# GpSimd reads out every state of a selective scan, and the sums over states become accumulating DMAs

## The chip, the core and the metric

The kernel runs on one core of a Trainium2 chip. A core has five engines, each with an instruction queue of its own that it works through in order: TensorE (PE, with its weight loads shown as PEld), VectorE (DVE), ScalarE (ACT), GpSimd (POOL) and SyncE (SP, which here only issues DMAs). They meet through semaphores. The metric is device time in microseconds (us) from start to end of one execution, lower is better.

## What is computed

One layer of a mixing network on `x` of shape (2, 128, 64, 256). A normalised copy of `x` goes through a Mamba block: for each of 128 sequences of 128 time steps, with 512 channels and 16 states,

```python
dt = softplus(dt_raw @ W_dt.T + b_dt)
# per time step, for every channel d and state s
dA = exp(dt[..., None] * A)
h  = h * dA + dt[..., None] * B[:, None, :] * u[..., None]
y  = einsum('bds,bs->bd', h, C)          # read-out: sum over the 16 states of h * C
y  = (y + u * D) * silu(z)
```

and then an output projection and a LayerNorm. The result, added to `x`, is normalised again and goes through eight dense experts of three 256 x 256 layers each, weighted by a softmax router, and is added once more.

## The kernel before

**Tiling.** The 128 partitions hold channels, so 512 channels are `DC` = 4 chunks. The columns `G` = 512 are 4 sequences of 128 time steps. There are `NG` = 32 groups of four sequences. A state tile `hbuf[s % 2]` is 128 x 2048, worked in two halves of 128 x 1024.

**Stages.** Every engine runs the same `body(k, ...)` for k = -1 to 33, and each call works on four groups at once: it projects group k + 1, scans group k, mixes out group k - 1 and runs the experts of group k - 2. In a body a loop over the 16 states `s` sets the order of everything; the steps of the other three groups are hung into it by hand at fixed values of `s`. One such body is called a stage below.

**The scan, per state and half.** TensorE broadcasts row s of B over the partitions into the bank `b_ps` with a one-hot matmul (L246). VectorE multiplies it with `dtu` into `dbu_ps` ("drive", L712). ScalarE has computed `da` = exp(dt A) (L474). VectorE runs the recurrence over time (`tensor_tensor_scan`, L722) into `hbuf`.

**The read-out, per state.** TensorE broadcasts row s of C into `c_ps` (L254). For odd states VectorE multiplies `hbuf` by `c_ps` in place (`read_out`, L731), between a drive and a scan. For even states ScalarE copies `c_ps` to `c_s` in SBUF (L565) and GpSimd multiplies (L853). For all states GpSimd adds the product to `yacc` (L861). The semaphore `y_added` of that addition frees the state buffer: the scan of state s + 2 waits for it.

**Other steps on these queues.** GpSimd also gates `yacc` with `zs` (L873), adds the bias and residual rows (L878, L882, L885), finishes softplus (L891, L895) and computes the scales of three LayerNorms (L833 to L840). VectorE also runs the convolution's taps (L697, states 1 to 4), weighs one expert half per state (L679), splits the projected B and C rows into a high and a low part (`low_rows`, L736, state 7), compensates softplus (L740, state 9), does the router's softmax (states 12 and 13) and multiplies `dt` by `u` (L768, state 15). SP issues, per stage, the load of the residual (L226), of the next `x` (L229) and the store of the output (L233).

Of the kernel before, what the change touches and what calls it, by code (L numbers as in the profile page):

```python
# [20 lines left out]
F32 = mybir.dt.float32  # L21
# [3 lines left out]
P = 128  # L25
NB, T, NN, DM = 2, 128, 64, 256
DI, DS, TAPS, RANK = 512, 16, 4, 16
NE = 8
# [4 lines left out]
G = TILES * T  # L33
# [18 lines left out]
def build(nc, x, w_in, w_out, w_x, w_dt, wr, w1, w2, wo, bo, vecs, rows, sel, ident, out):  # L52
    ctx = ExitStack()
    with ctx:
# [6 lines left out]
        def sem(name):  # L61
# [8 lines left out]
        c_s = sb("c_s", [P, G])  # L70
# [8 lines left out]
        a_neg = sb("a_neg", [P, DC, DS])  # L79
# [31 lines left out]
        b_ps = ps("b_ps", [P, G])  # L111
        c_ps = ps("c_ps", [P, G])
# [12 lines left out]
        b_ready, c_ready, exp_done, dbu_done, scan_done, hc_done, y_added = map(  # L125
            sem, ["b_ready", "c_ready", "exp_done", "dbu_done", "scan_done", "hc_done", "y_added"])
        c_copied, hp_done = map(sem, ["c_copied", "hp_done"])
# [70 lines left out]
        def _(sp):  # L198
# [20 lines left out]
            def body(k, par, project=False, scan=False, mix=False, experts=False):  # L219
                if mix:  # L220
                    f = k - 1
                    if not first(k, 2):
                        sp.wait_ge(t_ready, f)
                    if not first(k, 3):
                        sp.wait_ge(stored, 16 * (f - 1))
                    sp.dma_start(tiled(t_acc[1 - par]), x_rows(xv, f)).then_inc(res_loaded, 16)  # L226
                if project and not (isinstance(k, int) and k == NG - 2):
                    sp.wait_ge(xt_ps, 2 * (k + 2))
                    sp.dma_start(tiled(x_in), x_rows(xv, k + 2)).then_inc(x_loaded, 16)  # L229
                if experts:  # L230
                    q = k - 2
                    sp.wait_ge(y_done, 2 * NE * (q + 1))
                    sp.dma_start(x_rows(ov, q), tiled(t_acc[par])).then_inc(stored, 16)  # L233
# [6 lines left out]
        def _(pe):  # L240
            def broadcast_b(k, par, s):
                if s == 0:
                    pe.wait_ge(rows_ready, k + 1)
                if not (first(k, 1) and s == 0):
                    pe.wait_ge(dbu_done, 2 * (DS * k + s))
                pe.matmul(b_ps[:, :], sel_r[:, s:s + 1].to_broadcast([P, P]), rows_r[par][:, :],  # L246
                          start=True, stop=True).then_inc(b_ready, 1)

            def broadcast_c(k, par, s):
                if s % 2 == 1:  # L250
                    pe.wait_ge(c_copied, DS // 2 * k + (s + 1) // 2)
                elif not (first(k, 1) and s == 0):
                    pe.wait_ge(hc_done, DS * k + s)
# [63 lines left out]
            def body(k, par, project=False, scan=False, mix=False, experts=False):  # L317
# [101 lines left out]
                for s in range(DS):  # L419
# [3 lines left out]
                    if scan:  # L423
                        broadcast_c(k, par, s)
# [553 lines left out]
```

## Time and profile before

| what | value |
|---|---|
| median of 3 runs | 5409.7 us (5408.42 to 5411.77) |
| the profiled execution | 5409.4 us |
| its span, first to last instruction | 5407.6 us |
| VectorE busy | 4976.4 us, 92% of the span |
| GpSimd busy | 4545.4 us, 84% |
| TensorE busy | 4335.9 us, 80% |
| ScalarE busy | 3672.7 us, 68% |
| DMA | 62.88 MB, 12 GB/s on average |

The page gives an engine's busy time as the time in which an instruction was executing on it. Neighbouring instructions overlap somewhat, so a price is best taken from start to start. A line such as L861 is a line of the kernel's source; the tile names follow it as out<-in. An arrow <- before an engine names what ended an idle time.

### The profile page before, as it was taken

The numbers are of one execution on the slowest core, as the hardware profiler recorded it, in microseconds if no ns is written. First come the engines' busy times: TensorE is split into PE (matmuls) and PEld (weight loads), VectorE is DVE, ScalarE is ACT, GpSimd is POOL, SyncE is SP. The second block draws the span as 40 slices with busy tenths as digits, with TensorE's granted clock in tenths as the row PEclk, the third lists the DMA queues.
The fourth block names the chain that finished last, engine by engine and source line by source line (L and its number), as shares of the span: only waits on it lengthen the run. The fifth ranks groups of instructions, "written<-read, shape, count | busy, mean of one in ns | idle before, by whom it ended". The sixth has DMA issues, their size and how long they took to land.

```text
span 5407.6 us, 52096 instructions
## 1 busy us (share of the span) xinstructions
PE 4335.9 (80%) x13696; PEld 2519.0 (47%) x13696; DVE 4976.4 (92%) x3754; ACT 3672.7 (68%) x6658; POOL 4545.4 (84%) x2232
## 2 busy tenths in 40 slices
PE   3358888888888788888888888788888888888789
PEld 1124444444444444544444444444444454445455
DVE  4999999999999999999999999999999999999961
ACT  4566766777666777676777676777676677676653
POOL 3888888988888998888998888898888998888960
PEclk6579999999999999999999999999999999999999
DMA  2000000000000000000000000000000000000000
GB/s 80 4 8 0 12 12 13 12 13 4 8 13 12 13 12 8 5 12 13 12 13 8 4 13 12 13 12 8 5 12 13 12 13 8 4 12 8 8 8 8
DMA packets 31160, 62.88 MB, mean 12 GB/s; under 512 B 5152, under 2 KB 5424, under 8 KB 30320
## 3 DMA queue, kind: packets, MB, share of 16 engines
q1 hardware_dynamic: 30832, 59.09, 3.3%
q8 instruction: 135, 2.21, 0.2%
q14 instruction: 193, 1.58, 0.1%
HBM read 42.31 MB, written 16.78 MB: 11 GB/s over the span
## 4 chain that ended last, share of the span: by engine, by line
POOL 24%; DVE 24%; issue 24%; PE 16%; ACT 11%; DVEq 1%; POOLq 0%; SPq 0%; ACTq 0%; DMA 0%
POOL yacc L861 12%; DVE hbuf L722 11%; POOL hbuf L853 10%; DVE dbu_ps L712 7%; PE f_ps L259 6%; DVE dtu L697 3%; ACT da L474 3%; PE r_ps L312 3%; PE r_ps L301 2%; PE f_ps L293 2%; ACT dtu L602 1%; DVE dtu L768 1%; PE b_ps L246 1%; ACT h L514 1%; ACT o_n L506 1%
## 5 line engine op out<-in xcount | busy, mean ns | idle before, releaser
L861 POOL TENSOR_TENSOR yacc<-yacc,hbuf 128x1024 f32<-128x1024 f32 x1024 | 2531.8, 2479 | 401.4 <-DVE hbuf L731 345.4
L722 DVE TENSOR_TENSOR_SCAN hbuf<-da,dbu_ps 128x1024 f32<-128x1024 f32 x1024 | 2338.0, 2283 | 59.4 <-ACT da L474 3.7
L474 ACT ACTIVATE da<-dt,a_neg 128x508 f32<-128x508 f32 x2048 | 1348.2, 710 | 16.3 <-issue 9.8
L853 POOL TENSOR_TENSOR hbuf<-hbuf,c_s 128x1024 f32<-128x1024 f32 x512 | 1211.5, 2366 | 149.5 <-ACT c_s L565 149.5
L712 DVE TENSOR_TENSOR dbu_ps<-dtu,b_ps 128x1024 f32<-128x1024 f32 x1024 | 1251.9, 1223 | 89.8 <-PE b_ps L246 69.0
L514 ACT ACTIVATE h<-f_ps,bn 128x512 f32<-128x512 f32 x1024 | 789.6, 771 | 722.4 <-PE f_ps L259 722.0
L293 PE MATMUL f_ps<-wo_s,h 128*128 128x256 f32 x4096 | 1057.6, 387 | 0.9 <-ACT h L514 0.9
L259 PE MATMUL f_ps<-h,w_s 128*128 128x512 f32 x2048 | 1038.6, 633 | 0.0
L259 PE MATMUL f_ps<-t_t,w_s 128*128 128x512 f32 x2048 | 955.7, 598 | 0.0
L293 PEld LDWEIGHTS f_ps<-wo_s,h 128*128 128x128 f32 x4096 | 752.7, 194 | 165.3 <-issue 71.8
L312 PE MATMUL r_ps<-x_t,w_in_s 128*128 128x512 f32 x1024 | 563.0, 677 | 188.6 <-DVE dtu L697 174.4
L731 DVE TENSOR_TENSOR hbuf<-hbuf,c_ps 128x1024 f32<-128x1024 f32 x512 | 621.9, 1215 | 45.2 <-PE c_ps L254 44.4
L254 PE MATMUL c_ps<-rows_r,sel_r 128*128 128x512 f32 x512 | 397.7, 777 | 244.1 <-DVE hbuf L731 244.1
L259 PEld LDWEIGHTS f_ps<-h,w_s 128*128 128x128 f32 x2048 | 406.5, 208 | 391.3 <-issue 378.4
L259 PEld LDWEIGHTS f_ps<-t_t,w_s 128*128 128x128 f32 x2048 | 388.7, 191 | 377.4 <-issue 365.5
L246 PE MATMUL b_ps<-rows_r,sel_r 128*128 128x512 f32 x512 | 283.8, 554 | 332.6 <-DVE dbu_ps L712 331.5
L679 DVE SCALAR_TENSOR_TENSOR t_acc<-f_ps,wgt,t_acc 128x512 f32<-128x512 f32 x512 | 373.2, 729 | 153.8 <-PE f_ps L294 153.8
L545 ACT ACTIVATE dtu<-r_ps,vec 128x512 f32<-128x512 f32 x128 | 88.0, 687 | 605.4 <-PE r_ps L312 605.4
L294 PE MATMUL f_ps<-bo_s,sel_r 128*128 128x256 f32 x1024 | 489.3, 478 | 0.0
L312 PEld LDWEIGHTS r_ps<-x_t,w_in_s 128*128 128x128 f32 x1024 | 199.2, 206 | 430.2 <-DVE dtu L697 223.0
L246 PEld LDWEIGHTS b_ps<-rows_r,sel_r 128*128 128x128 f32 x512 | 102.8, 201 | 540.5 <-DVE dbu_ps L712 512.1
L697 DVE SCALAR_TENSOR_TENSOR dtu<-r_ps,vec,dtu 128x508 f32<-128x508 f32 (+2 forms) x384 | 280.1, 729 | 28.7 <-ACT dtu L545 25.4
(90 smaller groups left out, 4275.6 us busy)
## 6 DMA issues: line engine op xcount, KB each, us to landing
x_in<-in_x SPq DMA_DIRECT2D x32, 512.0 KB, 3.4
t_acc<-in_x SPq DMA_DIRECT2D x32, 512.0 KB, 3.5
out_y<-t_acc SPq DMA_DIRECT2D x32, 512.0 KB, 2.7
w_s<-in_w SPq DMA_DIRECT2D x2, 2048.0 KB, 10.0
wo_s<-in_wo SPq DMA_DIRECT2D x1, 2048.0 KB, 16.6
w_in_s<-in_w_in SPq DMA_DIRECT2D x1, 1024.0 KB
w_out_s<-in_w_out SPq DMA_DIRECT2D x1, 512.0 KB
row<-in_rows SPq DMA_DIRECT2D x1, 260.0 KB
```

The source lines that it names most:

```text
L259: mm = pe.matmul(bank[:, :], w[:, e, c, half * P:(half + 1) * P], act[:, c, :], start=(c == 0), stop=(c == KC - 1))
L293: pe.matmul(out, h2[:, c, tile * P:(tile + 1) * P], wo_s[:, e, c, :], start=(c == 0), stop=False)
L294: mm = pe.matmul(out, sel_r[:, e:e + 1].to_broadcast([P, P]), bo_s[:, :], start=False, stop=True)
L312: mm = pe.matmul(bank, w_in_s[:, c, col:col + P], xt[:, c, :], start=(c == 0), stop=(c == KC - 1))
L474: ins = act.activation(by_time(da[s % 2][:, d, :], 1), by_time(dt[par][:, d, :], 1), ACT.Exp, scale=a_neg[:, d, s:s + 1])
L514: act.activation(h[:, half, :], bank(half)[:, :], ACT.Relu, scale=bn[:, layer, 0, e, half:half + 1], bias=bn[:, layer, 1, e, half:half + 1 ...
L697: dve.scalar_tensor_tensor(out=uv[:, :, back:T], in0=bank[:, :, 0:T - back], scalar=vec[:, col:col + 1], in1=uv[:, :, back:T], op0=ALU.mul ...
L712: dve.tensor_tensor(dbu_ps[:, :, :], dtu[par][:, part, :], spread(b_ps, part), ALU.mult).then_inc(dbu_done, 1)
L722: dve.tensor_tensor_scan(hf, df, dbu_ps[:, :, :].rearrange("p c t -> p (c t)"), 0.0, ALU.mult, ALU.add).then_inc(scan_done, 1)
L731: dve.tensor_tensor(hh, hh, spread(c_ps, two(half)), ALU.mult).then_inc(hc_done, 1)
L853: pool.tensor_tensor(h, h, c, ALU.mult).then_inc(hp_done, 1)
L861: pool.tensor_tensor(y, y, h, ALU.add).then_inc(y_added, 1)
```

## The change

All products of states with C are moved to GpSimd. The additions into `yacc` leave GpSimd's arithmetic: each becomes a DMA that GpSimd issues, which adds `hbuf` to `yacc` in SBUF (`accum_op=ALU.add`), one per state and half; a semaphore per half, `y_moved`, counts their landing in place of `y_added`. GpSimd issues the addition of one half behind the product of the next half (`may_add`, `product`, `add`). C is no longer broadcast by TensorE: ScalarE copies the 32 rows of B and C to `bc_row`, SP stores the C rows to memory (`c_hbm`), and loads each row to all 128 partitions into one of two buffers `c_s`. The freed PSUM bank becomes a second `b_ps`. `a_neg` shares the storage of `vec`. The diff, cut to its core:

```diff
-        c_s = sb("c_s", [P, G])
+        c_s = [sb(f"c_s{i}", [P, G]) for i in range(2)]
+        bc_row = sb("bc_row", [2 * DS, G])
+        c_hbm = nc.dram_tensor("c_hbm", (2, DS, G), F32, kind="Internal").ap()
-        b_ps = ps("b_ps", [P, G])
-        c_ps = ps("c_ps", [P, G])
+        b_ps = [ps(f"b_ps{i}", [P, G]) for i in range(2)]
...
```

On SP, whose body becomes a loop over `s`:

```diff
+                def load_c(g, side, s):
+                    if not (first(g, 1) and s < 2):
+                        sp.wait_ge(hp_done, 2 * (DS * g + s - 1))
+                    sp.dma_start(c_s[s % 2][:, :], c_hbm[side, s:s + 1, :].to_broadcast([P, G])
+                                 ).then_inc(c_loaded[s % 2], 16)
+                for s in range(DS):
+                    if scan and s < DS - 1:
+                        load_c(k, par, s + 1)
+                    if mix and s == 1:
...
+                        sp.dma_start(tiled(t_acc[1 - par]), x_rows(xv, f)).then_inc(res_loaded, 16)
+                    if s == 2 and project and not (isinstance(k, int) and k == NG - 2):
...
+                    if project and s == 7:
+                        sp.wait_ge(c_row, p + 1)
+                        sp.dma_start(c_hbm[1 - par, :, :], bc_row[DS:2 * DS, :]).then_inc(c_stored, 16)
+                    if project and s == DS - 1:
+                        sp.wait_ge(c_stored, 16 * (p + 1))
+                        load_c(k + 1, 1 - par, 0)
+                    if experts and s == DS - 1:
+                        sp.wait_ge(y_done, 2 * NE * (q + 1))
...
```

On TensorE `broadcast_c` is removed, and `broadcast_b` waits for one state less:

```diff
-                if not (first(k, 1) and s == 0):
-                    pe.wait_ge(dbu_done, 2 * (DS * k + s))
+                if not (first(k, 1) and s < 2):
+                    pe.wait_ge(dbu_done, 2 * (DS * k + s - 1))
...
```

On ScalarE `copy_c` is removed, and state 6 copies the rows:

```diff
+                        if not first(k, 0):
+                            act.wait_ge(c_stored, 16 * p)
+                        act.copy(bc_row[:, :], r_ps[0:2 * DS, :]).then_inc(c_row, 1)
...
```

On VectorE `read_out` is removed; in `step` and in `low_rows`:

```diff
-                        dve.wait_ge(y_added, 2 * i - 3 + half)
+                        dve.wait_ge(y_moved[half], 16 * (i - 1))
+                    dve.wait_ge(c_row, p + 1)
...
```

On GpSimd `gather` is replaced:

```diff
+                def product(g, s, half):
+                    i, h = DS * g + s, hbuf[s % 2][:, two(half), :]
+                    if half == 0:
+                        pool.wait_ge(c_loaded[s % 2], 8 * DS * g + 16 * (s // 2 + 1))
+                    pool.wait_ge(scan_done, 2 * i + 1 + half)
+                    c = c_s[s % 2][:, :].unsqueeze(1).to_broadcast([P, 2, G])
+                    pool.tensor_tensor(h, h, c, ALU.mult).then_inc(hp_done, 1)
+                def may_add(g, s, half):
+                    i = DS * g + s
+                    pool.wait_ge(hp_done, 2 * i + 1 + half)
+                    if s == 0 and half == 0:
+                        pool.wait_ge(skip_ready, g + 1)
+                    if s > 0:
+                        pool.wait_ge(y_moved[half], 16 * i)
+                def add(into, s, half):
+                    y, h = into[:, two(half), :], hbuf[s % 2][:, two(half), :]
+                    pool.dma_start(y, h, accum_op=ALU.add).then_inc(y_moved[half], 16)
...
+                    if scan and s > 0:
+                        may_add(k, s - 1, 0)
+                        product(k, s - 1, 1)
+                        add(yacc[par], s - 1, 0)
...
-                    if scan:
-                        gather(k, yacc[par], s, 0)
+                    if scan and s > 0:
+                        may_add(k, s - 1, 1)
+                        product(k, s, 0)
+                        add(yacc[par], s - 1, 1)
```

## Rows read from the trace of the kernel before

**Rows 1.** Page, part 1: busy us, share of the span and instructions by engine

```profile
PE 4335.9 (80%) x13696; PEld 2519.0 (47%) x13696; DVE 4976.4 (92%) x3754; ACT 3672.7 (68%) x6658; POOL 4545.4 (84%) x2232
```

**Rows 2.** Windows, two stages: us, busy PE PEld DVE ACT POOL, PEclk, DMA, GB/s

```profile
553.00:714.00 161.00, 135.33 (x428) 78.61 (x427) 154.75 (x118) 114.26 (x209) 141.86 (x69) 0.94 0.03 10
...
4861.00:5023.00 162.00, 133.73 (x428) 78.23 (x428) 155.10 (x119) 114.49 (x209) 142.88 (x70) 0.94 0.02 7
```

**Rows 3.** By tile (`hbuf`, `yacc`): ns min/median/max, first and last start in us

```profile
L722 DVE TENSOR_TENSOR_SCAN hbuf<-da,dbu_ps x1024: 2272/2286/2290, 90.6 to 5224.3; 128x1024 f32<-128x1024 f32 x171
...
L861 POOL TENSOR_TENSOR yacc<-yacc,hbuf x1024: 2337/2359/4427, 96.5 to 5228.4; 128x1024 f32<-128x1024 f32 x171
...
L740 DVE SCALAR_TENSOR_TENSOR yacc<-zs,yacc x32: 2291/4014/4041, 69.8 to 5018.2; 128x2048 f32<-128x2048 f32 x32
```

**Rows 4.** Page, part 4: the chain that ended last, by line

```profile
POOL yacc L861 12%; DVE hbuf L722 11%; POOL hbuf L853 10%; DVE dbu_ps L712 7%; PE f_ps L259 6%; DVE dtu L697 3%; ACT da L474 3%; PE r_ps L312 3%; PE r_ps L301 2%; PE f_ps L293 2%; ACT dtu L602 1%; DVE dtu L768 1%; PE b_ps L246 1%; ACT h L514 1%; ACT o_n L506 1%
```

**Rows 5.** All waits: engine, line, what it waited for: us, times, longest

```profile
POOL yacc L861 <- DVE hbuf L731: 345.4, 195, 4.6
...
DVE dbu_ps L712 <- PE b_ps L246: 69.0, 32, 2.8
...
DVE hbuf L731 <- PE c_ps L254: 44.4, 58, 2.1
```

**Rows 6.** Timeline of VectorE in mid-kernel: start us, us, engine, line, operation

```profile
2739.65 2.28 DVE L722 TENSOR_TENSOR_SCAN hbuf<-da,dbu_ps 128x1024 f32<-128x1024 f32 x1
2741.85 0.73 DVE L679 SCALAR_TENSOR_TENSOR t_acc<-f_ps,wgt,t_acc 128x512 f32<-128x512 f32 x1
2742.49 1.22 DVE L712 TENSOR_TENSOR dbu_ps<-dtu,b_ps 128x1024 f32<-128x1024 f32 x1
2743.81 2.29 DVE L722 TENSOR_TENSOR_SCAN hbuf<-da,dbu_ps 128x1024 f32<-128x1024 f32 x1
2746.13 1.23 DVE L712 TENSOR_TENSOR dbu_ps<-dtu,b_ps 128x1024 f32<-128x1024 f32 x1
2747.47 2.29 DVE L722 TENSOR_TENSOR_SCAN hbuf<-da,dbu_ps 128x1024 f32<-128x1024 f32 x1
2749.79 1.23 DVE L712 TENSOR_TENSOR dbu_ps<-dtu,b_ps 128x1024 f32<-128x1024 f32 x1
2750.93 1.22 DVE L731 TENSOR_TENSOR hbuf<-hbuf,c_ps 128x1024 f32<-128x1024 f32 x1
2752.06 2.28 DVE L722 TENSOR_TENSOR_SCAN hbuf<-da,dbu_ps 128x1024 f32<-128x1024 f32 x1
```

**Rows 7.** Groups by line: operation, count, busy us, mean ns, idle before

```profile
L731 DVE TENSOR_TENSOR hbuf<-hbuf,c_ps 128x1024 f32<-128x1024 f32 x512 | 621.9, 1215 | 45.2 <-PE c_ps L254 44.4
...
L861 POOL TENSOR_TENSOR yacc<-yacc,hbuf 128x1024 f32<-128x1024 f32 x1024 | 2531.8, 2479 | 401.4 <-DVE hbuf L731 345.4 <-POOL hbuf L853 30.9 <-issue 0.2
...
L853 POOL TENSOR_TENSOR hbuf<-hbuf,c_s 128x1024 f32<-128x1024 f32 x512 | 1211.5, 2366 | 149.5 <-ACT c_s L565 149.5
...
L697 DVE SCALAR_TENSOR_TENSOR dtu<-r_ps,vec,dtu 128x508 f32<-128x508 f32 (+2 forms) x384 | 280.1, 729 | 28.7 <-ACT dtu L545 25.4
...
L612 ACT CAST rows_r<-r_ps 128x512 fp32r<-128x512 f32 x32 | 18.3, 573 | 14.5 <-PE r_ps L377 14.5
```

**Rows 8.** Timeline of SP's queue, start and mid-kernel: start us, us, line

```profile
6.30 3.11 SPq L207 DMA_DIRECT2D w_x_s<-in_w_x  x2
...
885.15 0.37 SPq L229 DMA_DIRECT2D x_in<-in_x  x1
```

**Rows 9.** Page, parts 3 and 6: queue's packets, MB, share; issues, KB, landing us

```profile
q1 hardware_dynamic: 30832, 59.09, 3.3%
...
x_in<-in_x SPq DMA_DIRECT2D x32, 512.0 KB, 3.4
t_acc<-in_x SPq DMA_DIRECT2D x32, 512.0 KB, 3.5
out_y<-t_acc SPq DMA_DIRECT2D x32, 512.0 KB, 2.7
w_s<-in_w SPq DMA_DIRECT2D x2, 2048.0 KB, 10.0
```

More of the change, by code:

```diff
@@ L243, in broadcast_b @@
                     pe.wait_ge(rows_ready, k + 1)
-                if not (first(k, 1) and s == 0):
-                    pe.wait_ge(dbu_done, 2 * (DS * k + s))
-                pe.matmul(b_ps[:, :], sel_r[:, s:s + 1].to_broadcast([P, P]), rows_r[par][:, :],
+                if not (first(k, 1) and s < 2):
+                    pe.wait_ge(dbu_done, 2 * (DS * k + s - 1))
+                pe.matmul(b_ps[s % 2][:, :], sel_r[:, s:s + 1].to_broadcast([P, P]), rows_r[par][:, :],
                           start=True, stop=True).then_inc(b_ready, 1)
[L249 to L253, printed above, removed]
-                pe.matmul(c_ps[:, :], sel_r[:, DS + s:DS + s + 1].to_broadcast([P, P]), rows_r[par][:, :],
-                          start=True, stop=True).then_inc(c_ready, 1)
             def layer(bank, w, e, half, act):
@@ L559, in gate_z @@
                     act.activation(zs[:, d, :], r_ps[:, :], ACT.Silu).then_inc(zs_ready, 1)
-                def copy_c(s):
-                    act.wait_ge(c_ready, DS * k + s + 1)
-                    if not (first(k, 1) and s == 0):
-                        act.wait_ge(hp_done, DS * k + s)
-                    act.copy(c_s[:, :], c_ps[:, :]).then_inc(c_copied, 1)
                 def copy_xt(c):
@@ L586, in body @@
                     expert_part(s, 0)
-                    if scan and s % 2 == 0:
-                        copy_c(s)
                     if mix and s == 5:
@@ L711, in drive @@
                         dve.wait_ge(scan_done, 2 * (DS * k + s) + half)
-                    dve.tensor_tensor(dbu_ps[:, :, :], dtu[par][:, part, :], spread(b_ps, part),
+                    dve.tensor_tensor(dbu_ps[:, :, :], dtu[par][:, part, :], spread(b_ps[s % 2], part),
                                       ALU.mult).then_inc(dbu_done, 1)
@@ L774, in body @@
                         drive(s, 0)
-                    if s > 0 and s % 2 == 0 and scan:
-                        read_out(k, s - 1, 1)
-                    elif s == 0 and mix:
-                        read_out(f, DS - 1, 1)
                     if scan:
@@ L865, in body @@
                     if mix and s == 0:
-                        gather(f, yacc[1 - par], DS - 1, 1)
-                    if scan and s > 0:
-                        gather(k, yacc[par], s - 1, 1)
+                        may_add(f, DS - 1, 0)
+                        product(f, DS - 1, 1)
+                        add(yacc[1 - par], DS - 1, 0)
+                        may_add(f, DS - 1, 1)
+                        pool.tensor_tensor(half_bn[:, 0:1], consts[:, 0, 0:1], consts[:, 0, 0:1], ALU.add)
+                        add(yacc[1 - par], DS - 1, 1)
+                        if scan:
+                            product(k, 0, 0)
                     if mix and s in (0, 1):
                         y, z = yacc[1 - par][:, two(half), :], zs[:, two(half), :]
-                        pool.wait_ge(y_added, 2 * DS * (f + 1))
+                        pool.wait_ge(y_moved[half], 16 * DS * (f + 1))
                         pool.wait_ge(zs_ready, DC * f + 2 * half + 2)
                         pool.tensor_tensor(y, y, z, ALU.mult).then_inc(gated, 1)
+                    if scan and s > 0:
+                        may_add(k, s - 1, 0)
+                        product(k, s - 1, 1)
+                        add(yacc[par], s - 1, 0)
                     gamma, beta = (row[:, c:c + DM].unsqueeze(1).to_broadcast([P, TILES, DM])
@@ L899, in body @@
                         scale_and_bias(LN_C, k + 2)
-                    if scan:
-                        gather(k, yacc[par], s, 0)
+                    if scan and s > 0:
+                        may_add(k, s - 1, 1)
+                        product(k, s, 0)
+                        add(yacc[par], s - 1, 1)
+                    elif scan and not mix:
+                        product(k, 0, 0)
                     if mix and s == 9:
```

56 lines of the change are left out of this document (14 added, 42 removed).

## The prediction

> **What bounds the kernel now.** I read the busy times first [rows 1]: VectorE 92%, GpSimd 84%, TensorE 80%. A share over the whole span says little, so next come two of the thirty-odd repeating stages [rows 2]: of 161 to 162 us VectorE works 155, GpSimd 142, TensorE 134 to 135, ScalarE 114, DMA 2 to 3%. The scans run from 90.6 to 5224.3 us in 1024 half-steps [rows 3], so a stage takes (5224.3 - 90.6) / 1023 x 32 = 160.6 us on average, 32 stages make 5139 us, and the rest (91 us of start, 183 us of last expert work) is hardly touched. The chain of waits [rows 4] runs through GpSimd's additions and products (12% and 10%) and VectorE's scans and drives (11% and 7%): two engines that hold each other up, VectorE the fuller one. GpSimd's 345.4 us of waits for VectorE's product [rows 5] show the same from the other side. VectorE's own waits that the change touches are small: 69.0 us for the B row, 44.4 us for the C row [rows 5].
>
> **VectorE loses sixteen products a stage.** The price is start to start, since neighbours overlap [rows 6]: with a product between drive and scan a half-step takes 2752.06 - 2747.47 = 4.59 us, without one 2747.47 - 2743.81 = 3.66. So a product is worth 0.93 us, not the 1.215 us of its busy time [rows 7], because the scan behind it now waits for its drive in the open. 16 x 0.93 = 14.9 us a stage, and the C wait goes with it (44.4 / 32 = 1.4). VectorE then needs 160.6 - 16.3 = 144.3 us.
>
> **B's second bank** can give at most 69.0 / 32 = 2.2 us a stage. I take nothing: TensorE's program order is unchanged, and the 69.0 us are 32 waits, one a stage [rows 5], so they hang on one place of its queue and not on the bank, which every state shares. TensorE itself loses sixteen C broadcasts and is further from binding.
>
> **GpSimd.** A stage loses 32 additions of 2.479 us and gains 16 products of 2.366 us [rows 7]: 141.9 - 79.3 + 37.9 = 100.5 us. It also issues 32 accumulating DMAs. Call the time of one issue on this engine x; nothing in this trace shows one. The nearest rows are SP's issues [rows 8]: 0.37 us for a 512 KB load, 3.11 / 2 = 1.55 us for a load in many small pieces. The other end is the addition that it replaces, 2.48 us. Below nothing is excluded, as the issue stands in the queue between two products. I take x = 1.2, nearer to SP's dearer row since a sum names source, destination and result: 100.5 + 38.4 = 139 us.
>
> **The DMA loop is the new wait.** Before product (s, half 1) GpSimd waits until the addition of the same half of state s-1 has landed; then come the product, the issue, the flight. So one state takes at least 2.36 + x + L, with L the flight from the end of the issue, and everything queued on GpSimd behind that wait (the other half's product and issue, gating, the LayerNorm passes) waits too. VectorE's scan of state s+2 waits for the same landing. L by rows [rows 9]: 512 KB lands in 2.7 us (store) to 3.5 us (load), 2 MB in 10.0 us. 59.09 MB took 3.3% of 16 engines' 5407.6 us, or 20.7 GB/s each, so 512 KB is 1.6 us of data time. A sum reads its destination as well, so I add 1.6 once: 3.4 - 0.4 + 1.6 = 4.6 us, bounds 2.3 and 10. The loop is 2.4 + 1.2 + 4.6 = 8.2 us a state, 131 us a stage.
>
> The Trainium skill (DMA: Bandwidth & Descriptors, Anatomy of one DMA — SWDGE (gpsimd) path) gives a DMA issued from GpSimd about 2.0 us plus its bytes at 436 GB/s. With both reads counted that is an estimate of 4.4 us for x + L together, a loop of 6.8 us and VectorE as the bound; no run here shows it yet.
>
> **C rows.** Sixteen loads of 256 KB a stage from SP, each after both products of state s-2 and two products ahead of its use, which is over 4.7 us + 2x; half of a 512 KB load that lands in 3.5 us fits. If it did not, each miss would delay the product by the difference. SP's queue changes order: the residual load now stands behind C row 1, the x load behind C row 2, the C store's wait for ScalarE's copy ahead of C row 9, and the output store's wait for the last weighing ahead of the next stage's C row 1. Each awaited step is done at that point of the stage or soon after, so I charge nothing. ScalarE loses eight copies and gains one a stage; VectorE's low-row step now waits for that one, with at most the 0.57 us of a copy in the open [rows 7].
>
> **Why the sum is more than the largest of three.** Per stage: VectorE 144.3, GpSimd 139, loop 131. They peak in different states. VectorE: 3.66 + 4.16 = 7.8 us a plain state with one weighing [rows 6]; the other 19.2 us are twelve taps (12 x 0.73 [rows 7]) in states 1 to 4 and some 10 us in states 7, 9, 12, 13 and 15. GpSimd: 2 x 2.36 + 2.4 = 7.1 plain, 9.5 in states 0, 1, 4, 7, 8, 12 and 13, 11.8 in state 11, 8.8 in 6, 9 and 14. Loop: 8.2 everywhere. The greatest by state, summed, is 155.5 us: the stage if nothing evened out. VectorE can run up to two states ahead (two state buffers), so some does, and 144.3 would be all of it. I take 150. The end gets some 5 us longer, as one issue and flight follow the last scan. Against the profiled execution (5409.4 us, span 5407.6; median of the runs 5409.7): 5409 - 32 x 10.6 + 5 = **5075 us**, and 4890 to 5260 for the two ends.
>
> **Rivals.**
> 1. *VectorE alone binds* (x under 0.8, L under 4): 5409 - 32 x 16.3 = 4885 us, 4850 with part of the B waits. For it: DMA is nearly idle now. Against: no row shows an issue that cheap on GpSimd.
> 2. *The sum in the DMA engines is slow; slower than before.* Place: the wait for the landing. It decides from 160.6 / 16 = 10.04 us a state, x + L = 7.6. If the engines add at half the rate that I assumed, data time is 6.3 us, L = 7.8, the loop 11.4, the stage 182: 5409 + 32 x 21.5 = about 6100 us. For it: no sum of any rate is in the trace, and the loop has no slack but L. Against: 2 to 3% DMA load, one such DMA per half-state.
> 3. *The issue is dear, GpSimd becomes the bound.* It decides from 100.5 + 32x = 160.6, x = 1.9. At x = 2.2 the stage is 171, with some unevenness 174: about 5830 us. A row speaks for such a price: GpSimd's addition takes 2.359 us mostly but up to 4.427 us, and the compensation beside it 4.014 instead of 2.291 [rows 3], so the two engines can shut each other out. If an issue has to wait for a VectorE instruction, it costs about that much. The Trainium skill (SBUF — State Buffer, SBUF: two separate sides) has a rule of this sort: while VectorE runs an operation in a two-port mode, GpSimd cannot write its descriptors. The lock in these rows is with a two-input operation, of which a stage has few, so I give it less.
> 4. *It does not pay:* unevenness eats all and the time stays. There is no reason for it to land just there.
>
> **How the numbers follow.** Forecast 0.42, rival 1 0.13, rival 2 0.20, rival 3 0.18, in between or none 0.07. A measurement of this kernel tells 0.2% from no change. Faster: forecast, rival 1 and a little of the rest, 0.57; within 0.2% 0.03; slower: rivals 2 and 3 and the rest, 0.40. Both signs weigh, so beside the forecast's own 4890 to 5260 the range reaches to 4850 on one side and over rivals 3 and 2 to 6120 on the other.
>
> **What would show it.** Right: VectorE busy near 4355 us (4976 less 622), GpSimd's DMA issues near 1.2 us, landings near 5 us, scans that wait little for landings, product waits spread over states 11 to 13. Rival 1: VectorE over 96% busy. Rival 2: GpSimd and VectorE both idle a third, waiting for DMAs. Rival 3: GpSimd's issues over 1.9 us and no idle time there. I would be wrong through x or L, which no row of this trace fixes, or through a C row that lands late.

## The result, and the profile after

The change takes the kernel from 5410.7 to **5286.2 us** (medians of four runs each): a ratio of 0.977 (0.975 to 0.979), 2.3% faster. The forecast was 5075 us, 6.2% faster. The direction came out; the size is well under half. The time lies inside the whole range, which also covers the rivals, but above the forecast's own 4890 to 5260 us.

Page of the kernel after, part 1 (against [rows 1]):

```profile
PE 4230.1 (80%) x13184; PEld 2452.2 (46%) x13184; DVE 4384.3 (83%) x3242; ACT 3566.1 (67%) x6434; POOL 4120.0 (78%) x2776
```

VectorE lost 592 us of work, about what was forecast (4355 us of busy time), but the span only 121. It is 83% busy instead of 92%, and no other engine is fuller.

Windows of the kernel after, two stages: us, busy PE, PEld, DVE, ACT, POOL, PEclk, DMA share, GB/s (against [rows 2]):

```profile
553.00:710.00 157.00, 130.31 (x412) 76.32 (x411) 136.85 (x102) 110.75 (x201) 127.78 (x87) 0.93 0.67 144
...
4761.00:4918.00 157.00, 128.89 (x413) 75.34 (x413) 137.14 (x102) 111.09 (x202) 128.04 (x87) 0.95 0.67 141
```

Of 157 us VectorE now works 137 and GpSimd 128. The DMA engines went from 2 to 3% to 67%.

By tile, kernel after (ns min/median/max, first and last start; against [rows 3]):

```profile
L724 DVE TENSOR_TENSOR_SCAN hbuf<-da,dbu_ps x1024: 2285/2287/2290, 91.2 to 5103.7; 128x1024 f32<-128x1024 f32 x171
L841 POOL TENSOR_TENSOR hbuf<-hbuf,c_s x1024: 2327/2367/3304, 93.7 to 5107.8; 128x1024 f32<-128x1024 f32 x171
L853 POOL DMA_DIRECT2D yacc<-hbuf x1024: 837/898/1853, 99.6 to 5110.8; - x171
...
DMA to landing us min/median/max: 4.3/6.1/9.5
```

The stage is (5103.7 - 91.2) / 1023 x 32 = 156.8 us, where it was 160.6; 32 x 3.8 = 122 us is the whole gain. What follows the last scan is as long as before (183 us).

Chain that ended last, by line (against [rows 4]), and VectorE's and GpSimd's largest waits during the scans (what waited, for what, us, times, longest; against [rows 5]):

```profile
DMA yacc<-hbuf 30%; POOL hbuf L841 10%; PE f_ps L268 6%; PE r_ps L310 4%; ACT da L481 3%; PE f_ps L302 3%; DVE dtu L699 3%; DVE dbu_ps L714 2%; POOL yacc L853 2%; ACT h L521 2%; PE r_ps L321 2%; PE r_ps L386 2%; DVE hbuf L724 2%; POOL zs L892 2%; ACT yacc L558 1%
```

```profile
DVE hbuf L724 <- DMA yacc<-hbuf: 383.4, 291, 6.4
DVE t_acc L681 <- PE f_ps L303: 73.1, 64, 2.0
DVE dbu_ps L714 <- PE b_ps L263: 47.3, 39, 3.4
...
POOL hbuf L841 <- DMA yacc<-hbuf: 414.5, 226, 4.4
POOL ln_tmp L822 <- ACT t_t L492: 235.4, 60, 7.3
...
POOL yacc L870 <- DMA yacc<-hbuf: 67.0, 44, 3.6
```

The sums' landings took the first place in the chain. VectorE's scans wait 383.4 us for them, 12 us a stage: more than the stage lacks of the forecast's 150. They wait only 291 times in 1024, so the question is where. A second wait is new: VectorE's weighing (`t_acc`) stood 73.1 us, 2.3 us a stage, for TensorE's third expert layer. In the kernel before it hardly did (same columns):

```profile
DVE t_acc L679 <- PE f_ps L294: 2.2, 7, 0.7
```

Page of the kernel after, parts 3 and 6 (packets, MB, share of 16 engines; then KB and us to landing; against [rows 9]):

```profile
q0 software_dynamic: 147456, 536.94, 51.7%
q1 hardware_dynamic: 105584, 194.39, 13.2%
...
yacc<-hbuf POOLq DMA_DIRECT2D x1024, 512.0 KB, 6.1
c_s<-c_hbm SPq DMA_DIRECT2D x512, 256.0 KB, 3.6
x_in<-in_x SPq DMA_DIRECT2D x32, 512.0 KB, 7.2
```

A sum lands 6.1 us after the start of its issue (5.8 forecast for issue and flight). The `x` load beside the sums and the C loads takes 7.2 us instead of 3.4.

Groups by line, kernel after (count, busy us, mean ns, idle before; against [rows 7]):

```profile
L841 POOL TENSOR_TENSOR hbuf<-hbuf,c_s 128x1024 f32<-128x1024 f32 x1024 | 2545.8, 2486 | 605.8 <-DMA yacc<-hbuf 418.7
...
L735 DVE SCALAR_TENSOR_TENSOR yacc<-zs,yacc 128x2048 f32<-128x2048 f32 x32 | 73.2, 2286 | 11.4 <-ACT zs L633 11.4
...
L747 DVE TENSOR_TENSOR lg<-lg,sm 128x16 f32<-128x16 f32 x32 | 38.0, 1189 | 1.1
```

GpSimd's products wait for the landings of the sums before them, and for no C row. The last two lines, VectorE operations with two inputs in SBUF, come back below.

**Where the waits are.** GpSimd and VectorE at the start of a stage, kernel after (start us, us, instruction, [idle before it <- what ended it]):

```profile
2602.59 0.87 POOL L853 DMA_DIRECT2D yacc<-hbuf  x1 [0.24 <-issue]
2603.20 2.66 POOL L841 TENSOR_TENSOR hbuf<-hbuf,c_s 128x1024 f32<-128x1024 f32 x1
2607.60 2.35 POOL L870 TENSOR_TENSOR yacc<-yacc,zs 128x1024 f32<-128x1024 f32 x1 [1.74 <-DMA yacc<-hbuf]
2610.13 2.37 POOL L870 TENSOR_TENSOR yacc<-yacc,zs 128x1024 f32<-128x1024 f32 x1 [0.18 <-DMA yacc<-hbuf]
2612.45 2.37 POOL L841 TENSOR_TENSOR hbuf<-hbuf,c_s 128x1024 f32<-128x1024 f32 x1
2614.75 0.88 POOL L853 DMA_DIRECT2D yacc<-hbuf  x1
2615.36 2.65 POOL L841 TENSOR_TENSOR hbuf<-hbuf,c_s 128x1024 f32<-128x1024 f32 x1
2617.66 1.20 POOL L853 DMA_DIRECT2D yacc<-hbuf  x1
2622.16 2.34 POOL L841 TENSOR_TENSOR hbuf<-hbuf,c_s 128x1024 f32<-128x1024 f32 x1 [3.30 <-DMA yacc<-hbuf]
```

```profile
2616.88 1.22 DVE L714 TENSOR_TENSOR dbu_ps<-dtu,b_ps 128x1024 f32<-128x1024 f32 x1
2622.18 2.29 DVE L724 TENSOR_TENSOR_SCAN hbuf<-da,dbu_ps 128x1024 f32<-128x1024 f32 x1 [4.08 <-DMA yacc<-hbuf]
```

GpSimd's queue holds two gating passes (L870) ahead of the product and the sum of state 0. That sum leaves at 2614.75, lands at 2622.2, and the scan of state 2, which overwrites its source, stands 4.08 us for it. (An issue costs 2615.36 - 2614.75 = 0.61 us of the queue; its row shows 0.88 because it overlaps the next product.) I averaged the time from scan to scan over stages 3 to 29, by state; in brackets is VectorE's wait for landings in it. Below the kernel after stand runs that the next section describes:

```
us a stage        0-2         3-6    7-9         10-11  12         13-14  15     all
after             31.4 (2.9)  38.2   30.6 (4.4)  17.5   12.1 (3.8) 16.9   11.1   157.8 (11.9)
short_sums        28.2        37.6   29.7 (2.1)  17.3   12.9 (1.9) 16.6   11.4   153.7 (4.1)
third_buffer      28.5        38.1   27.8        19.5   12.2       17.6   11.2   155.0 (0.5)
  + wait_after    28.1        38.7   30.5        17.4   19.7       17.5   11.7   163.5
no_router_lock    27.9        37.9   30.5        17.3   7.8        25.6   12.0   158.9
gate_later        28.5        38.2   30.8 (4.5)  17.4   12.0 (3.5) 17.0   11.2   155.0 (8.8)
joined            28.8        36.9   30.7 (4.5)  17.5   11.4 (1.0) 17.6 (4.1) 11.1  154.1 (10.6)
joined_ln_later   27.5        36.9   29.1        15.9   13.0 (0.8) 18.9 (4.9) 14.6  156.0 (6.0)
```

The waits sit in three places: state 2 (gating ahead of the sum), states 7 to 9 (GpSimd stands for ScalarE's LayerNorm squares: of the 235.4 us above, 6.4 us a stage in state 6 and 1.6 in state 9), and state 12 (two softplus passes in state 11).

### The profile page after: what moved, and what is told of

Same layout as the page of the kernel before. It is cut to its first block, busy times and chain, and to the rows that moved or that the text cites. A ratio compares the mean times of both kernels' runs of the same rounds, so it can differ in the third digit from the quotient of the medians.

```text
span 5286.7 us, 50855 instructions
## 1 busy us (share of the span) xinstructions
PE 4230.1 (80%) x13184; PEld 2452.2 (46%) x13184; DVE 4384.3 (83%) x3242; ACT 3566.1 (67%) x6434; POOL 4120.0 (78%) x2776
## 3 DMA queue, kind: packets, MB, share of 16 engines
q0 software_dynamic: 147456, 536.94, 51.7%
q1 hardware_dynamic: 105584, 194.39, 13.2%
## 4 chain that ended last, share of the span: by engine, by line
DMA 30%; PE 18%; POOL 17%; issue 15%; ACT 13%; DVE 7%; POOLq 0%; DVEq 0%; SPq 0%; ACTq 0%
DMA yacc<-hbuf 30%; POOL hbuf L841 10%; PE f_ps L268 6%; PE r_ps L310 4%; ACT da L481 3%; PE f_ps L302 3%; DVE dtu L699 3%; DVE dbu_ps L714 2%; POOL yacc L853 2%; ACT h L521 2%; PE r_ps L321 2%; PE r_ps L386 2%; DVE hbuf L724 2%; POOL zs L892 2%; ACT yacc L558 1%
## 5 line engine op out<-in xcount | busy, mean ns | idle before, releaser
L841 POOL TENSOR_TENSOR hbuf<-hbuf,c_s 128x1024 f32<-128x1024 f32 x1024 | 2545.8, 2486 | 605.8 <-DMA yacc<-hbuf 418.7
L724 DVE TENSOR_TENSOR_SCAN hbuf<-da,dbu_ps 128x1024 f32<-128x1024 f32 x1024 | 2341.8, 2287 | 477.8 <-DMA yacc<-hbuf 383.4
L481 ACT ACTIVATE da<-dt,vec 128x508 f32<-128x508 f32 x2048 | 1343.3, 707 | 45.7 <-DVE hbuf L724 29.7
L268 PE MATMUL f_ps<-t_t,w_s 128*128 128x512 f32 x2048 | 998.4, 620 | 79.1 <-DVE t_acc L681 78.6
L302 PE MATMUL f_ps<-wo_s,h 128*128 128x256 f32 x4096 | 1038.8, 382 | 0.9 <-ACT h L521 0.9
L853 POOL DMA_DIRECT2D yacc<-hbuf x1024 | 1028.7, 1006 | 3.8 <-issue 3.4
L321 PE MATMUL r_ps<-x_t,w_in_s 128*128 128x512 f32 x1024 | 605.5, 722 | 341.6 <-DVE dtu L699 186.3
L263 PE MATMUL b_ps<-rows_r,sel_r 128*128 128x512 f32 x512 | 330.1, 645 | 50.7 <-DVE dbu_ps L714 50.7
L310 PE MATMUL r_ps<-w_out_s,yacc 128*128 128x256 f32 x1024 | 261.7, 414 | 72.9 <-DVE dtu L699 72.2
L310 PEld LDWEIGHTS r_ps<-w_out_s,yacc 128*128 128x128 f32 x1024 | 211.2, 209 | 132.0 <-DVE dtu L699 80.3
L822 POOL TENSOR_TENSOR ln_tmp<-ln_var,consts 128x4 f32<-128x4 f32 x96 | 40.7, 424 | 279.7 <-ACT t_t L492 279.7
## 6 DMA issues: line engine op xcount, KB each, us to landing
wo_s<-in_wo SPq DMA_DIRECT2D x1, 2048.0 KB, 16.6
```

The lines of the kernel that those rows point to most:

```text
L268: mm = pe.matmul(bank[:, :], w[:, e, c, half * P:(half + 1) * P], act[:, c, :], start=(c == 0), stop=(c == KC - 1))
L302: pe.matmul(out, h2[:, c, tile * P:(tile + 1) * P], wo_s[:, e, c, :], start=(c == 0), stop=False)
L310: mm = pe.matmul(r_ps[:, j * DM:(j + 1) * DM], yacc_f[:, c, tile * P:(tile + 1) * P], w_out_s[:, c, :], start=(c == 0), stop=(c == DC - 1))
L321: mm = pe.matmul(bank, w_in_s[:, c, col:col + P], xt[:, c, :], start=(c == 0), stop=(c == KC - 1))
L481: ins = act.activation(by_time(da[s % 2][:, d, :], 1), by_time(dt[par][:, d, :], 1), ACT.Exp, scale=a_neg[:, d, s:s + 1])
L724: dve.tensor_tensor_scan(hf, df, dbu_ps[:, :, :].rearrange("p c t -> p (c t)"), 0.0, ALU.mult, ALU.add).then_inc(scan_done, 1)
```

## The experiments

The theories of the first four runs: A, "the flight" (the landing itself is too late, and VectorE takes what a shorter one gives), and B, "the queue" (a sum leaves late because of what GpSimd's queue holds ahead of it).

**Short sums.** Edit: each sum adds 128 of 1024 columns.

```diff
-pool.dma_start(y, h, accum_op=ALU.add).then_inc(y_moved[half], 16)
+pool.dma_start(y[:, 0, 0:T], h[:, 0, 0:T], accum_op=ALU.add).then_inc(y_moved[half], 16)
```

> Each accumulating DMA adds only the first 128 of its 1024 columns (so most of the read-out's sum is left out); the count of DMAs, their issue, order and waits stay. Theory A, the flight: the bytes make the landing late, so with an eighth of them the landing comes about 4 us after the issue instead of 6.1, VectorE's 12 us of landing waits per stage all but vanish, and the time is about 4900 to 4930 us. Theory B, the queue: the waits come from steps that hold up GpSimd's queue in states 0, 6 and 11, and 2 us less of flight shortens each of the three stalls by about 2 us, 6 us a stage: about 5090 us.

5157.8 us, 0.954 (0.952 to 0.955). Sums land in 3.5 us and landing waits fall from 383 to 120 us, yet only 128 us are gained. Between the two theories: what took the rest back is above all VectorE's operations with two inputs in SBUF. Four lines have them (L735, L747, L756, L763); together they grew from 201 to 313 us, L747, 16 elements wide, from 1.19 to 3.02 us each. VectorE's waits for the third expert layer rose only from 73 to 87 us up to the last scan. (The 161 us in a later expectation also counts waits behind the last scan, which this run reaches earlier.)

**LayerNorm step behind the product.** Edit: `scale_and_bias(LN_O)` of state 6 moves behind that state's next product and sum.

> GpSimd's scale of the output LayerNorm in state 6, which waits some 6.4 us a stage for ScalarE's statistics, is moved behind the next product and addition of the same state. Theory A: the flight is unchanged, so the time stays within 0.5% of 5286 us. Theory B: the 4.4 us of landing waits that VectorE has in states 7 to 9 mostly vanish, 32 x 3 to 4.4 us less: 5145 to 5190 us.

5282.9 us, 0.976 (0.974 to 0.978): no change. GpSimd's wait for ScalarE's squares fell from 235 to 98 us, but its next step (the gamma pass in state 7) then waited 93 us for ScalarE's normalisation.

**Softplus pass behind the product.** Edit: the second of the two passes of state 11 moves behind the product and the sum.

> The second of GpSimd's two softplus passes in state 11 (4.7 us back to back) is moved behind the product and addition of the same state. Theory A: within 0.5% of 5286 us. Theory B: the 3.7 us of landing waits that VectorE has in state 12 shrink by about half to all: 5165 to 5230 us.

5285.2 us, 0.977 (0.975 to 0.979): no change. The waits of state 12 fell from 3.8 to 0.9 us a stage, but L747 grew from 1.19 to 3.66 us.

**One bank for B.** Edit: `b_ps` is one bank again, and TensorE waits for the previous state's second drive.

> B has one PSUM bank again, so TensorE's broadcast of a state waits for both drives of the state before; all else as in the changed kernel. Both theories: the second bank is not what the time hangs on, 0 to 1% slower, 5286 to 5340 us. If the bank brought the gain by itself, the time goes back towards 5410 us.

5263.1 us, 0.973 (0.971 to 0.974): the second bank costs 23 us. The trace shows where: VectorE's waits for the third expert layer are 50.0 us here and 73.1 with two banks, and the difference lies in state 5 (0.3 and 1.2 us a stage). With two banks TensorE stands still for some 2.3 us in one piece in state 4, ahead of the output projection (L310), in every one of stages 3 to 29; with one bank its longest idle time there is 1.25 us. In 14 of these 27 stages the granted clock is then at its lower level, 1.2 GHz, for 3.4 us, and VectorE waits 2.0 us in state 5; in the other 13, and in all 27 with one bank, it stays at 2.4 GHz there, and VectorE waits 0.3 us. Two stretches of the kernel after at that place, the first at the lower level, the second at the upper (columns as for [rows 2]):

```profile
1386.80:1390.10 3.30, 3.13 (x7) 2.52 (x8) 3.20 (x3) 0.00 (x0) 2.74 (x2) 0.50 0.40 89
1545.50:1549.00 3.50, 3.50 (x17) 3.09 (x18) 3.36 (x3) 0.00 (x0) 2.51 (x3) 1.00 0.55 121
```

So neither theory held alone: a stall that was removed came back as another. The next four runs tested theory C, other stalls close behind.

**Wait behind the product.** Edit, in both halves (`stand_in` is a one-column operation):

```diff
-may_add(k, s - 1, 0)
 product(k, s - 1, 1)
+may_add(k, s - 1, 0)
+stand_in(2 * s)
 add(yacc[par], s - 1, 0)
```

> GpSimd's wait for the landing of the previous sum of the same half stands behind the product instead of ahead of it (a one-column operation in front of the sum carries the wait). So the product no longer lies in the loop landing, product, issue, landing: the loop falls from 2.3 + 0.6 + 6.1 = 9.0 us a state to 0.6 + 6.1 = 6.7. Theory A (landing waits are all that keeps the stage of 156.8 us from the 144.3 us of VectorE): VectorE's waits for landings (383 us) fall under 100 us and the time with them, to 5000 us or below. Theory C (close behind the landing stand other stalls, TensorE's expert chain and the lock of VectorE's two-input operations, and they take what one stall leaves): landing waits fall by as much, but VectorE's waits for the third expert layer rise over 130 us and the two-input rows grow, as with short sums; time 5140 to 5210 us.

5512.1 us, 1.019 (1.017 to 1.021), slower than before. Neither theory: landing waits stayed (372 us up to the last scan), so taking the product out of the loop did not clear them; whether the stand-ins, 1024 more instructions in GpSimd's queue, put back what the shorter loop gave is not shown. Waits for the third layer stayed at 73 us. L747 went from 1.19 to 7.59 us, and the four lines with two SBUF inputs from 201 to 467 us together, more than the whole loss. (The 9.0 us of the expectation counts the issue twice: the 6.1 us run from its start, so the loop was 2.3 + 6.1 = 8.4 us.)

**A third state buffer.** Edit, with the waits moved to match:

```diff
-hbuf = [sb(f"hbuf{i}", [P, DC, G]) for i in range(2)]
+hbuf = [sb(f"hbuf{i}", [P, DC, G]) for i in range(3)]
+hb = [hbuf[n] for n in [0, 1, 2] * 5 + [1]]
```

> Three buffers for the states instead of two, so a scan overwrites a state whose sum was issued three states ago; for the room the second expert layer reads the first one's weights (the output differs, the work does not). The sums, their order and GpSimd's waits stay. Theory A: VectorE's waits for landings go (under 30 us), the loop of 9.0 us a state, 145 us a stage, becomes the bound: 5286 - 32 x 11 = about 4930 us. Theory C: the landing waits go just as much, yet the time stays at 5120 to 5190 us, since VectorE then waits for TensorE's third layer (over 130 us, 73 now) and its two-input operations meet GpSimd's passes again (router row over 2.5 us, 1.19 now).

5198.0 us, 0.961 (0.959 to 0.962). VectorE's waits in this run up to the last scan (same columns as above):

```profile
DVE dbu_ps L715 <- PE b_ps L264: 140.4, 41, 9.2
DVE t_acc L682 <- PE f_ps L304: 112.4, 90, 3.7
DVE hbuf L726 <- DMA yacc<-hbuf: 27.9, 38, 8.0
```

Landing waits are gone, 11.4 us a stage, and the stage is only 2.8 us shorter. As theory C had it, waits for TensorE rose, the third layer's by 39 us (to 112, not over 130) and the B row's by 93, nearly all in state 10 (3.9 us a stage, 0.9 in the kernel after). The four lines with two SBUF inputs grew by 118 us, the router's subtraction (L749 here) to 4.15 us. In the table: states 0 to 2 and 7 to 9 gain 2.9 and 2.8, 10 and 11 lose 2.0, and in state 12 the longer subtraction takes back all that the landing wait gave.

**Both together.**

> Both edits together: three state buffers (second expert layer with the first one's weights) and GpSimd's wait for the landing behind the product. No landing can hold VectorE, and the loop of sums is 6.7 us a state, 107 us a stage. Theory A: VectorE alone binds, 144 us a stage: about 4885 us. Theory C: as with either edit alone within 40 us, 5100 to 5190 us; VectorE's waits for TensorE are its largest.

5451.2 us, 1.008 (1.006 to 1.009): 7 us of waits for landings in the whole run, and slower than before. VectorE and GpSimd of this run in state 12:

```profile
2801.40 0.15 DVE L744 SCALAR_TENSOR_TENSOR lg<-r_ps,row 128x16 f32<-128x16 f32 x1
...
2801.79 11.68 DVE L749 TENSOR_TENSOR lg<-lg,sm 128x16 f32<-128x16 f32 x1
2813.39 1.22 DVE L715 TENSOR_TENSOR dbu_ps<-dtu,b_ps 128x1024 f32<-128x1024 f32 x1
```

```profile
2801.39 2.97 POOL L904 TENSOR_TENSOR dt<-dt,zs 128x1024 f32<-128x1024 f32 x1
2803.70 2.97 POOL L843 TENSOR_TENSOR hbuf<-hbuf,c_s 128x1024 f32<-128x1024 f32 x1
2806.02 0.80 POOL L859 TENSOR_TENSOR half_bn<-consts 128x1 f32<-128x1 f32 x1
2806.16 1.52 POOL L855 DMA_DIRECT2D yacc<-hbuf  x1
2806.76 3.28 POOL L843 TENSOR_TENSOR hbuf<-hbuf,c_s 128x1024 f32<-128x1024 f32 x1
2809.07 1.13 POOL L859 TENSOR_TENSOR half_bn<-consts 128x1 f32<-128x1 f32 x1
2809.20 1.85 POOL L855 DMA_DIRECT2D yacc<-hbuf  x1
2809.81 3.61 POOL L904 TENSOR_TENSOR dt<-dt,zs 128x1024 f32<-128x1024 f32 x1
2817.07 2.36 POOL L843 TENSOR_TENSOR hbuf<-hbuf,c_s 128x1024 f32<-128x1024 f32 x1 [3.65 <-DVE hbuf L726]
```

A 16-element subtraction with both inputs in SBUF (L749) takes 11.68 us and ends at 2813.4, just when GpSimd comes to its first gap (2809.81 + 3.61 = 2813.42). The one with an input in PSUM (L744) took 0.15 us. Here it is not one GpSimd instruction that it waits for but the whole gapless run of them; the same coincidence, to 0.04 us, stands in 30 of the 32 stages of this run, and of the run with the wait behind the product alone. It is no general rule: in the kernel before, the compensation (L740) that began at 1947.42 was done after 4.04 us, at 1951.46, while two back-to-back additions kept GpSimd busy from 1946.95 to 1953.67.

**Short sums without the bias matmul.** Edit: the third layer's matmul with `bo_s` is left out.

> Short sums (128 of 1024 columns are added) and no bias matmul in the experts' third layer: both are left out of the output. It takes some 15 us a stage from TensorE's busy time and shortens the chain product, third layer, weighing. Theory A: TensorE is not on the path, the time stays within 20 us of the short sums' 5158 us. Theory C: TensorE's expert chain is what stands behind the landing: VectorE's waits for the third layer fall from 161 us to under 60 us, and the time falls to 5030 to 5090 us.

5132.7 us, 0.949 (0.947 to 0.950), 25 us less, of which 9 lie behind the last scan. Up to the last scan the waits for the third layer fell from 87 to 44 us, under the 60 that theory C named, but the scans gained only 15 us: the router's subtraction took 18 us more, and `low_rows` waited 13 us longer for ScalarE's copy. So TensorE's amount of work does set these waits, but they are not what keeps the time up; that part of theory C falls.

From here on theory D is tested: a sum's place in GpSimd's queue sets the landing waits, and VectorE's operations with two SBUF inputs need GpSimd's gaps.

**The router's subtraction left out.** Edit, on the run with both; a softmax is the same without it.

```diff
-dve.tensor_reduce(sm[:, 0, :], lg[:, :, :], AX, ALU.max).then_inc(lg_step, 1)
-dve.wait_ge(lg_step, LG_STEPS * f + 2)
-dve.tensor_tensor(lg[:, :, :], lg[:, :, :], sm[:, 0, :].unsqueeze(2).to_broadcast([P, GN, NE]),
-                  ALU.subtract).then_inc(lg_step, 1)
```

> The slower of the two runs with three buffers (5451 us: three state buffers, second expert layer with the first one's weights, wait for the landing behind the product), now without the subtraction of the row's maximum ahead of the softmax's exponential. That 128x16 operation took 11.08 us there and 1.19 us in the kernel after. Theory D (VectorE's operations with two inputs from memory cannot begin while GpSimd runs without a gap; GpSimd's waits for landings are what gave them gaps): 32 x 11 us go, to 5090 to 5180 us, unless the next such operation takes the gap's place. Theory B (a queue that is simply too full): the stage is bound by GpSimd's work of about 160 us with stand-ins, the time stays above 5400 us.

5313.1 us, 0.981 (0.980 to 0.983): 138 us less than with it, where 352 were there to be had. The next operation with two SBUF inputs took its place (groups by line; count, busy us, mean ns):

```profile
L753 DVE TENSOR_TENSOR wgt<-lg,sm 128x16 f32<-128x16 f32 x32 | 288.1, 9003 | 1.1
L737 DVE SCALAR_TENSOR_TENSOR yacc<-zs,yacc 128x2048 f32<-128x2048 f32 x32 | 133.3, 4165 | 11.7 <-ACT zs L634 11.7
```

With the subtraction the first of these took 1.49 us and the second 4.79; in the kernel after, 0.53 and 2.29.

**The same with the softplus pass moved.**

> As the run that moved the second softplus pass behind the next product (5285 us, no gain: landing waits fell by 91 us, the router's 128x16 subtraction grew from 1.19 to 3.66 us), without that subtraction of the maximum. Theory D (the lock ate it): 32 x 3.6 us = 115 us less, 5170 to 5200 us. If the moved pass only shifted the wait to another place: 5270 to 5290 us.

5284.6 us, 0.976 (0.975 to 0.978): no gain. The subtraction was gone from state 12, but a landing wait of 3.9 us stood in state 13: the stall moved on, and theory D's 115 us did not come.

**Joined, and joined with the LayerNorm later.** Edits: one bank, no maximum, softplus and gating behind product and sum; then the LayerNorm and router steps one state later.

> One bank for B, no subtraction of the maximum, the second softplus pass and both gating passes moved behind the product and the sum of their state. Takes away the places where GpSimd's queue is late in states 0 to 2 and 11 to 12, but not the LayerNorm chain in states 6 to 9. Theory D: 5286 - 23 (bank) - 100 (state 11, 12) - 32 x 2.5 (state 2) = about 5080 us, up to 5160 where the waits move on to the next place. If landing waits only move: 5240 or more.

> The run before with the LayerNorm steps of states 6 to 10 (scale and bias, gamma, addition, second LayerNorm, transposes, router) one state later, so that GpSimd does not stand 6 us a stage in front of ScalarE's squares. Theory D: a further 32 x 3 to 4 us, about 4970 to 5060 us. If the LayerNorm chain waits on itself wherever it stands: the same as the run before within 30 us.

5164.3 us, 0.954 (0.952 to 0.955), the fastest version that leaves out no part of the output, and 5231.2 us, 0.967 (0.965 to 0.968). The second has no landing wait left in states 7 to 9, yet is slower. Most of it is VectorE's wait for the third expert layer, 212.9 us against 44.0 up to the last scan. The rows with two SBUF inputs add 68 us, those of states 9 and 15 (L735, L758) going from 2.28 to 2.95 and 3.03 us.

**Gating alone, and with one bank.**

```diff
-if mix and s in (0, 1):
+if mix and s in (1, 2):
...
-    if s > 0:
+    if not (first(g, 1) and s == 0):
         pool.wait_ge(y_moved[half], 16 * i)
```

The gating of half s - 1 now stands behind the product and the sum of half 0 in its state, and the first sum of a stage takes over the wait for the last landing that the gating had.

> Only the two gating passes are moved: from states 0 and 1, ahead of product and sum, to states 1 and 2, behind them. Theory D (what GpSimd's queue stands on ahead of a sum is what VectorE's scan of two states later waits for): the landing wait of state 2 (2.84 us a stage) and GpSimd's wait ahead of the gating go, the gain of the joined run is almost all here: 5286 - 32 x 3 = about 5180 to 5200 us. If the joined run's gain came from the bank and the router: 5260 us or more.

> The gating passes moved as in the run before, and one bank for B instead of two. If the parts add up: 23 us below the run before, about 5160 us, equal to the joined run, which then owes nothing to the softplus pass and the maximum. If the second bank only mattered beside the early gating: the same as the run before.

5191.3 us, 0.959 (0.958 to 0.961), and 5170.6 us, 0.956 (0.954 to 0.957). Moving two passes of 2.4 us gives 95 us, 3.0 a stage, as much as the wait in state 2 (2.84). One bank adds 21. Almost all of the joined gain is here. The place in the queue is not the whole of it: with the gating moved, the sums of state 0 also land in 5.8 us instead of 7.1 (medians of stages 3 to 29). The bank's 21 us lie where the 23 lay: with two banks the lower clock stood in state 4 or 5 of 18 of 27 stages, with one in none.

**Narrow C loads.** Edit: C loads bring 64 of 512 columns.

> The kernel after with C loads of 64 of 512 columns (the products of the other columns take zeros), so that the loads of the C rows bring 32 KB instead of 256 KB. If their traffic makes the sums slow to land: the sums land in under 5.5 us instead of 6.1 and the time falls by 32 x 2 us or more, under 5220 us. If not: landing 5.9 to 6.1 us and 5260 to 5290 us.

5202.3 us, 0.961 (0.959 to 0.962): 84 us less. Landings of this run (KB, us):

```profile
yacc<-hbuf POOLq DMA_DIRECT2D x1024, 512.0 KB, 5.4
```

The C rows' traffic makes each sum land 0.7 us later, and VectorE's waits for landings are 84 us shorter without it (299 instead of 383 us), the whole gain.

**Two DMAs a sum.**

> Each sum as two DMAs of half the size, 64 issues a stage instead of 32. At 0.60 us an issue in the queue GpSimd's stage gets 32 x 0.60 = 19 us fuller, of 126 now. Theory D: each sum leaves 0.6 us later and its first half lands earlier, its second about as before, so landing waits grow by some 0.6 us in the eight places where there are any: 5286 + 32 x 5 = about 5440 us, bounds 5330 and 5600. If issues have room beside the landing waits: within 30 us of 5286.

5688.9 us, 1.052 (1.050 to 1.053), above the bounds: the price of an issue was right (two take 1.14 us of the queue), but landing waits doubled to 23.4 us a stage instead of growing by 5.

**C by TensorE again.** Edit: on gate_later_one_bank, `c_ps` and ScalarE's copies return for all sixteen states; no C loads.

> As the run with later gating and one bank (5170.6 us), but the C rows come as in the kernel before from a TensorE broadcast into the free bank and a ScalarE copy, sixteen a stage, into the two C tiles; no C loads and no C store. Theory D: the sums land in 5.4 us (as with narrow C loads), worth 60 to 90 us, while TensorE's 16 x 0.63 us and ScalarE's 16 x 0.57 us a stage lie beside other work: 5080 to 5120 us. Rival: the copies delay ScalarE's decays and expert steps and TensorE's waits for the third layer grow, which eats it: 5160 us or more.

5280.5 us, 0.977 (0.975 to 0.979), 110 us more, as the rival had it, though the wait that it named is the smaller part: up to the last scan VectorE's waits for the third layer rose from 52 to 68 us, those for landings from 283 to 355. The sums land faster still:

```profile
yacc<-hbuf POOLq DMA_DIRECT2D x1024, 512.0 KB, 4.7
```

ScalarE got 235 us more work, and its later LayerNorm and softplus steps hold GpSimd: the landing waits are 12.2 us a stage again, in states 7 to 9, 12 and 15. The multiplication of `dt` by `u`, with two SBUF inputs, took 30 us more. So the C rows through memory earn their place, traffic included.

## Why the prediction came out as it did

- **VectorE's need of 144.3 us** stands. With no landing waits the plain half-steps are 3.66 and 4.17 us, as in [rows 6], and the shortest value of each column of the table, summed, is 27.5 + 36.9 + 27.8 + 15.9 + 7.8 + 16.6 + 11.1 = 143.6. That is put together from the best of several runs (the 7.8 of state 12 lacks the row's maximum and its subtraction, 0.17 us each at their shortest), and no run reached it in one piece.
- **The issue** was taken at twice its price (1.2 against 0.6 us), and with it GpSimd's 139 us (100.5 + 32 x 0.6 = 120). Rival 3 had no ground.
- **Issue and flight** came out at 6.1 us against 5.8, under the 7.6 of rival 2. The estimate by the Trainium skill (DMA: Bandwidth & Descriptors, Anatomy of one DMA — SWDGE (gpsimd) path) was 4.4 us: without the C loads the sums landed in 4.7, with them in 6.1, so it is near only where the DMA engines carry little else.
- **C rows** delay no product, as charged. What was not charged is their traffic on the sums, 84 us.
- **B's second bank** was taken at nothing, since TensorE's program order is unchanged. It costs 21 to 23 us: the order stayed, but where TensorE stands idle moved, and with it the clock. The 5 us at the end did not show.
- **The step that failed is "I take 150".** I had the greatest of the three by state summed, 155.5 us, and let VectorE's lead of two state buffers give half of the difference back. There was no such lead. By rows: the scan of half 1 of a state starts 4.17 us after that of half 0 and takes 2.29; its product takes 2.31 and stands in GpSimd's queue ahead of the sum of half 0, which lands 6.1 later: 14.9 us from the start of the scan of half 0. The buffer's next scan starts after two states of 3.66 + 4.17 = 7.83, 15.7 us. The slack is 0.8 us, and one GpSimd pass of 2.4 us ahead of a sum uses it up; only the states with convolution taps have more. The landing also varies, with medians by state from 5.2 to 7.2 us, so some states have less. So nothing evened out: 156.8 us was measured, where 150 was taken. The runs bear the slack out: 2.6 us less flight (short sums), 7.8 us more lead (third buffer) and the gating out of the way each cleared state 2.
- **That 156.8 lies so near the 155.5 is in part luck.** That sum held 1.2 us for the issue and a loop of 8.2 us, where the runs show 0.6 and 8.4. Two terms that it put at nothing nearly cancel: the new waits for the third expert layer (71 us more) and the shorter rows with two SBUF inputs (L740 and L768 were 122 and 92 us, L735 and L763 are 73 each, 69 us less).
- **And beyond that:** even without landing waits the stage did not fall to 144. GpSimd's waits for landings are also the gaps in which VectorE's operations with two SBUF inputs get in. [rows 3] showed that lock, and the prediction put it only to the issues. The kernel after gained from it at first: its compensation (L735) takes 2.29 us, where L740 took 4.01 at the median [rows 3]. Where the landing waits were taken away, the lock came back: of 355 us that the third buffer freed, 118 went into it, and 132 into waits for TensorE.

The Trainium skill (SBUF — State Buffer, SBUF: two separate sides) says that a VectorE instruction with two SBUF inputs contends with a GpSimd instruction that reads SBUF, and that the one that starts first blocks the other until it has finished. The traces agree on who contends; the 11.68 us row shows that the wait can last over many GpSimd instructions, until that queue has a gap.

Open: why the clock falls in state 4 or 5 of some stages with two banks and not of others; when a VectorE operation gets in between two back-to-back GpSimd instructions, as in the kernel before, and when it waits for the end of the run; and what of the waits for TensorE in the third-buffer run comes from the LayerNorm chain ahead of its transposes.

## What to carry to other kernels

When an addition becomes a DMA, compare the whole chain from a buffer's scan to the landing with the time until that buffer is needed again: if the slack is smaller than one instruction of the issuing queue, count each state at its greatest and smooth nothing. Then order that queue so that whatever can wait stands behind the sum: here moving two passes by one place gave 95 us, nearly as much as the change itself (125 us). And before a queue's waits are removed, look for which other engine lived on those gaps.

## What the runs showed of the hardware

- A VectorE operation on 128x16 elements with both inputs in SBUF took 0.18 to 13.2 us in one run (median 11.7, where GpSimd's queue ran on without a gap); with one input in PSUM, 0.15.
- An accumulating DMA of 512 KB from SBUF to SBUF costs its issuing queue 0.6 us, lands in 6.1 us (4.7 without the C loads, 3.5 for 64 KB with them), and 1024 of them took 51.7% of 16 engines over 5286.7 us, 2.7 us of data time each, where the prediction took 2 x 1.6.
- The `x` load of 512 KB lands in 7.2 us beside these sums and the C loads, in 3.5 beside the sums without the C loads and in 3.4 in the kernel before; the residual load in 7.0, 5.8 and 3.5.
- With a second PSUM bank for B, TensorE's longest idle time in state 4 was 2.3 us instead of 1.25, and in 14 and 18 of 27 stages (two runs) a stretch of 3.4 us at 1.2 GHz stood behind it; the two runs with one bank have none there. Behind such a stretch VectorE waited 2.0 us for TensorE, elsewhere 0.3.
